# Four scratch places, loads in pieces, and chain steps spaced out in a fused attention and expert kernel

## The chip, the cores and the metric

The kernel runs on the 8 cores of one Trainium2 chip. The 32 sequences are divided evenly, four to a core, and every core runs the same program on its own four without a word to the others. The metric is the device time of one execution in microseconds (us), which ends with the slowest core. Lower is better.

## The reference

One transformer layer on x of shape (B=32, S=256, D=128), in float32:

```python
h = layernorm(x)                       # eps 1e-5, no scale or shift
q, k, v = split_heads(h @ W_qkv + b_qkv)        # H=16 heads of HD=8
dist = clip(j - i, -64, 64) + 64                # 129 relative positions
score = (q/sqrt(8)) . k + (q/sqrt(8)) . rel_emb_k[dist]
attn = softmax(score)
ctx = attn @ v + sum_j attn[i, j] * rel_emb_v[dist]
x = x + ctx @ W_out + b_out
g = layernorm(x)
w = softmax over the two largest of g @ gate    # 8 experts, others 0
x = x + sum_n w[n] * ((silu(g @ w0[n]) * (g @ w1[n])) @ wo[n])   # hidden 256
```

All eight experts are computed for every token; the two weights that are not zero select among them in the sum.

## The kernel before

A core has NB = 4 sequences (in the code, batches) of 256 rows, cut into NC = 2 chunks of 128 query rows. A unit is one chunk of one batch, so there are 8 units; a unit has 8 slots of two heads each; that makes NS = 64 slots, 16 to a batch. Every engine has its own instruction stream, written by hand, with semaphores between them, and all of them step through the slots two at a time (`range(0, SLOTS, 2)`). I call such a step "pair s" after its first slot: pair 8 is slots 8 and 9. The experts (FFN) run in the same loop: from slot 28 (`FFN_SLOT`) to slot 91 one half of one expert of one batch is done per slot, so early pairs have attention alone, and pairs from 64 on have FFN alone.

**What a pair does.** TensorE (PE) multiplies the scores of both slots into the PSUM banks SA and SB (L538) together with the relative logits of the slots six ahead (`LEAD`, L531). Then come the stacked query rows of a later unit where due (L485, L486), the first FFN half (`hidden`, L649 to L651), the first set of transposes of the probabilities (L589, bank PT), an expert's output product (`output`, L664), the second FFN half, the second set of transposes, and last the products of the probabilities with the relative values (L606) and with the values (L623, L626, bank GX). VectorE (DVE) adds bias to scores, takes the row maximum and its negation in a custom instruction (L984, "the score pass"), copies half of the logits to `lrow` (L972), and does the element work of the FFN (L1065, L1071) and the sums over heads (L995). ScalarE (ACT) takes the other half of the logits, the exponentials (L829), and the copy of the transposed probabilities out of PSUM (`take_pT`, L843), which must be done before the next set of transposes can be written to PT.

**The chain.** Around these runs a chain of single steps for each batch, which prepares the next batch ahead of its first slot and finishes a batch behind its last. The tables `PRE` and `POST` set where each step stands: a slot relative to the batch's first slot and a half, which is one of four places in a pair (0 to 3, counted as slot within the pair times two plus the half). On PE place 0 stands ahead of the first transposes, place 1 behind them, place 2 ahead of the second transposes, place 3 behind them; on DVE places 0 and 1 follow the second score pass, place 2 the first FFN half, place 3 the second; on ACT place 0 follows the first exponentials, place 1 the first copy, place 2 the second exponentials, place 3 the second copy. Ahead of a batch: SUMS (statistics of its rows, L930), NORM (normalised rows, L942), ROWS_T (their transposes, L466), PROJECT (the projection of queries and keys, L475), HI_LO (splitting the result for the stacks, L950), the four STACK steps, VALUES (projection of the values, L522, and their eviction on DVE, L962). Behind it: CX0 and CX1 (transposes of the context of each unit, L731), CN_T (transposes of the normalised context, L738), OUT_PROJ (output projection, L745), NORM2 (second layer norm on DVE, L1029), XS (transposes, L753), GATE (gate product, L760), GATE_SUM and WEIGHTS (softmax and weights of the two experts on DVE, L1047 to L1061). All chain products on PE go through one PSUM bank, LX, and each waits until the one before it has been read. `EV_AT`, `CTX_AT` and the FFN's slots are not touched.

**The skewed logits.** The relative logits of a pair of slots are stored to a scratch in DRAM and loaded back along diagonals as a bias of the scores. Both go through SyncE's one queue, `store_logits` (L306) and `load_bias` (L317). In pair s the queue issues the store of pair s/2+3 and the load of pair s/2+2 (counted in pairs), in this order, and a wait ahead of a store keeps all behind it back. The scratch has two places for each of the two chunks; a store reuses the place of the pair before the last:

```python
                if q >= 2:
                    sp.wait_ge(s_br[(q - 2) % 4], 16 * ((q - 2) // 4 + 1))
```

Half a place outside the stored window, the margin, must hold zeros: two margins for chunk 0 are written at the start and two for chunk 1 behind the third store (L326). The same queue loads the rows of batch 1 (L324), the expert weights w0 at slot 1 and w1 at slot 4 (L336), 1 MB each, and wo at slot 16 (L339). GpSimd (POOL) splits w0 and w1, quarter by quarter, into a high and a low part (`split`) in slots 5 to 8 and 10 to 13.

## Time and profile before

| what | value |
|---|---|
| time, median of 3 runs | 290.47 us (289.38 to 291.13) |
| the profiled execution, its own time | 292.25 us |
| its span, from first to last instruction, slowest core (core 1) | 290.4 us |
| spans of the cores | 282.1 to 290.4 us |
| busy share of the span: PE / PE weight loads / DVE / ACT / POOL | 80 / 69 / 61 / 49 / 15 % |
| mean DMA rate of the core | 113 GB/s |

The page shows one execution, on its slowest core. A busy share is a mean over the early pairs, in which the FFN has not begun, and the late ones, in which PE has work nearly all the time; the same digit in the page's 40 slices (of 7.26 us each) is read stage by stage. The clock line gives TensorE's granted clock in tenths of full speed: 5 is the half clock, 1.2 GHz, and 9 nearly the full one, 2.4 GHz.

### The profile page before, as it was taken

What the parts mean: (1) busy time and instruction counts of PE and PEld (TensorE: products, weight loads), DVE (VectorE), ACT (ScalarE), POOL (GpSimd) and SP (SyncE); (2) the same over time, 40 slices, a digit from 0 to 9 for tenths busy, and PEclk for the clock granted to TensorE, in tenths of its full rate; (3) what the DMA queues carried; (4) which work ended last, traced back from release to release, by engine and by line L of the source; (5) the groups of instructions that cost most, each with busy time, mean ns of one, the idle gap of its engine ahead of it and who ended that gap; (6) DMA issues with size and microseconds to landing.
All of it is one profiled execution on the core that took longest, in us unless ns stands there. A gap on an engine that the chain in (4) does not pass through costs nothing.

```text
span 290.4 us, 6767 instructions; the slowest of 8 cores (282.1 to 290.4 us)
## 1 busy us (share of the span) xinstructions
PE 232.0 (80%) x2513; PEld 199.3 (69%) x2513; DVE 177.8 (61%) x599; ACT 141.4 (49%) x299; POOL 43.3 (15%) x63
## 2 busy tenths in 40 slices
...
PEclk9595555557977955597999999999999999999999
...
GB/s 158 213 121 182 226 209 201 211 204 110 111 158 204 112 111 109 108 111 111 109 93 128 110 110 111 131 131 108 160 147 165 0 20 3 2 0 3 20 0 18
DMA packets 42016, 32.97 MB, mean 113 GB/s; under 512 B 1792, under 2 KB 41088, under 8 KB 41856
## 3 DMA queue, kind: packets, MB, share of 16 engines
...
q8 instruction: 20, 0.33, 0.5%
q14 instruction: 12, 0.10, 0.1%
...
## 4 chain that ended last, share of the span: by engine, by line
PE 61%; DVE 15%; issue 9%; DMA 6%; ACT 5%; SPq 1%; POOL 1%; DVEq 0%; ACTq 0%; POOLq 0%
PE gx_b L606 10%; PE pt_b L589 9%; PE gx_b L664 6%; PE gx_b L623 6%; DVE sneg L984 4%; PE h_b L649 4%; DMA bias<-lscr 3%; ACT pT L843 3%; PE sa_b L538 3%; PE h_b L651 3%; PE h_b L650 3%; PE gx_b L626 3%; PE rb_b L664 2%; DMA mown<-ek_win 2%; ACT prob L829 2%
## 5 line engine op out<-in xcount | busy, mean ns | idle before, releaser
L829 ACT ACTIVATE prob<-sneg,nmax 128x256 f32<-128x256 f32 x128 | 57.9, 502 | 21.5 <-DVE nmax L984 21.4
L589 PE MATMUL pt_b<-small_sb,prob 128*128 128x128 f32 x256 | 47.0, 315 | 14.1 <-ACT pT L843 13.9
L984 DVE CUSTOM_DVE_ANT_0 sneg<-sa_b,bias 128x256 f32<-128x256 f32 x64 | 24.5, 420 | 42.1 <-PE sa_b L538 31.7
L589 PEld LDWEIGHTS pt_b<-small_sb,prob 128*128 128x128 f32 x256 | 34.5, 163 | 19.8 <-ACT prob L829 12.6
L843 ACT ACTIVATE pT<-pt_b 128x512 f32<-128x512 f32 x64 | 37.8, 591 | 20.8 <-PE pt_b L589 20.4
L995 DVE TENSOR_TENSOR mown<-gx_b,own 128x1024 f32<-128x1024 f32 x16 | 19.6, 1224 | 29.9 <-PE gx_b L606 29.9
L606 PE MATMUL gx_b<-pT,evt 128*64 128x128 f32 x384 | 32.0, 331 | 3.9 <-ACT pT L843 2.3
L649 PE MATMUL h_b<-xw_hi,w_hi 128*128 128x256 f32 x104 | 34.0, 327 | 0.1
L606 PEld LDWEIGHTS gx_b<-pT,evt 128*64 128x64 f32 x384 | 27.6, 170 | 7.7 <-issue 6.8
L651 PE MATMUL h_b<-xw_hi,w_lo 128*128 128x256 f32 x104 | 29.3, 282 | 0.0
L650 PE MATMUL h_b<-xw_lo,w_hi 128*128 128x256 f32 x104 | 29.2, 281 | 0.0
L664 PE MATMUL gx_b<-wo_sb,ffn 128*128 128x128 f32 x200 | 27.5, 282 | 0.5 <-DVE mown L995 0.4
L538 PE MATMUL sa_b<-qk 32*128 32x256 f32 x64 | 18.6, 372 | 11.1 <-DVE nmax L984 6.9
L664 PEld LDWEIGHTS gx_b<-wo_sb,ffn 128*128 128x128 f32 x200 | 25.2, 197 | 0.9 <-DVE mown L995 0.9
L984 DVE CUSTOM_DVE_ANT_0 sneg<-sb_b,bias 128x256 f32<-128x256 f32 x64 | 24.3, 417 | 0.0
L538 PEld LDWEIGHTS sa_b<-qk 32*128 32x128 f32 x64 | 11.3, 218 | 18.3 <-issue 11.2
L649 PEld LDWEIGHTS h_b<-xw_hi,w_hi 128*128 128x128 f32 x104 | 19.8, 190 | 3.1 <-DVE ffn L1065 0.4
L623 PE MATMUL gx_b<-pT,val 128*32 128x128 f32 x512 | 21.4, 288 | 0.4 <-DVE resid L1083 0.4
L850 ACT ACTIVATE ffn<-h_b 128x512 f32<-128x512 f32 x26 | 15.4, 591 | 10.2 <-PE h_b L651 10.2
L1083 DVE SCALAR_TENSOR_TENSOR resid<-gx_b,wf,resid 128x128 f32<-128x128 f32 x50 | 15.1, 343 | 8.0 <-PE gx_b L664 8.0
L650 PEld LDWEIGHTS h_b<-xw_lo,w_hi 128*128 128x128 f32 x104 | 19.9, 191 | 0.0
L651 PEld LDWEIGHTS h_b<-xw_hi,w_lo 128*128 128x128 f32 x104 | 19.6, 189 | 0.0
...
## 6 DMA issues: line engine op xcount, KB each, us to landing
lscr<-lrow SPq DMA_DIRECT2D x32, 384.0 KB, 3.3
bias<-lscr SPq DMA_DIRECT2D x32, 384.0 KB, 4.6
lscr<-pT SPq DMA_DIRECT2D x4, 256.0 KB, 5.2
pT<-vscr SPq DMA_DIRECT2D x1, 1024.0 KB, 6.2
ffn<-w SPq DMA_DIRECT2D x1, 1024.0 KB, 10.8
wo_sb<-w SPq DMA_DIRECT2D x1, 1024.0 KB, 8.8
...
```

The lines of the kernel that those rows point to most:

```text
L538: return mm(SCORE[s % 2][:, S * i:S * i + S], qk[rows, b % 2, g, 0, P * c:P * c + P], qk[rows, b % 2, g, 1, :], start=True, stop=True)
L589: last = tr(PT[:, S * kc + P * i:S * kc + P * i + P], prob[:, s % 4, i, P * kc:P * kc + P], ident)
L606: last = mm(GX[64 * par:64 * par + 64, P * a:P * a + P], evt[:, c, at, :], pT[:, w % 2, kc, :, 8 * t:8 * t + 8], start=(k == 0), stop=(k = ...
L623: mm(GX[32 * m:32 * m + 32, P * g:P * g + P], val[:, b % 2, kc, 4 * g + m, :], pT[:, w % 2, kc, 4 * g + m, :], start=(kc == 0), stop=False)
L649: mm(o_m, w01_hi[:, i, e, cols], xw_hi[:, b % 2, :], start=True, stop=False)
L650: mm(o_m, w01_hi[:, i, e, cols], xw_lo[:, b % 2, :], start=False, stop=False)
L651: last = mm(o_m, w01_lo[:, i, e, cols], xw_hi[:, b % 2, :], start=False, stop=True)
L664: last = mm(OUTB[k][:, D * c:D * c + D], act_of[j % RING][:, S * m + P * c:S * m + P * c + P], wo_sb[:, e, m, :], start=(m == 0), stop=(m ...
L829: f(prob[:, s % 4, i, :], sneg[:, s % 2, i, :], ACT.Exp, bias=nmax[:, s % 2, i:i + 1], scale=-1.0).then_inc(s_exp, 1)
L843: f(pT[:, w % 2, :, h0:h0 + 5:4, :], PT[:, :].rearrange("p (c h q) -> p c h q", c=NC, h=2), ACT.Copy).then_inc(s_pt, 1)
L984: V.tensor_tensor_reduce(out=sneg[:, s % 2, i, :], in0=SCORE[s % 2][:, S * i:S * i + S], in1=bias[:, q % 4, 2 * (s % 2) + i, col:col + S], ...
L995: V.tensor_tensor(mown[:, 4 * half:4 * half + 4, :, :].rearrange("p a h (e q) -> p (a h) e q", e=2), GX[:, :].rearrange("p (k q) -> p k q" ...
```

## The change

It has two halves. The first is in the DMA queue: the scratch gets four places for each chunk in place of two, so that a store waits only for the load eight pairs earlier; the margins become four for each chunk, those of chunk 0 at the start, those of chunk 1 one a pair in slots 0, 2, 4 and 6; w0 is loaded in four pieces of 256 KB in slots 0 to 6, w1 in slots 8 to 14, wo in slots 18 to 24, one a pair, and GpSimd splits a quarter every second slot (4 to 10 and 12 to 18), each after its own piece. The second half is the two tables. In places (pair relative to the batch's first slot, place in the pair): NORM from pair -14 place 1 to place 0; ROWS_T from -14 place 2 to -12 place 0; PROJECT from -12 place 0 to place 2; HI_LO from -12 place 1 to -10 place 0; VALUES from -2 place 0 to -10 place 2; OUT_PROJ from 24 place 0 to place 1; NORM2 from 24 place 2 to place 3; XS from 24 place 3 to 26 place 1; GATE from 26 place 0 to place 2; GATE_SUM from 26 place 2 to 28 place 0; WEIGHTS from 26 place 3 to 28 place 1. No arithmetic is added or taken away.

```diff
-PRE = {"SUMS": (-16, 0), "NORM": (-14, 1), "ROWS_T": (-13, 0), "PROJECT": (-12, 0), "HI_LO": (-12, 1),
-       "STACK0": (-8, 0), "STACK1": (-8, 0), "STACK2": (-6, 0), "STACK3": (-4, 0), "VALUES": (-2, 0)}
-POST = {"CX0": (14, 0), "CX1": (22, 0), "CN_T": (23, 0), "OUT_PROJ": (24, 0), "NORM2": (25, 0), "XS": (25, 1),
-        "GATE": (26, 0), "GATE_SUM": (27, 0), "WEIGHTS": (27, 1)}
+PRE = {"SUMS": (-16, 0), "NORM": (-14, 0), "ROWS_T": (-12, 0), "PROJECT": (-11, 0), "HI_LO": (-10, 0),
+       "STACK0": (-8, 0), "STACK1": (-8, 0), "STACK2": (-6, 0), "STACK3": (-4, 0), "VALUES": (-9, 0)}
+POST = {"CX0": (14, 0), "CX1": (22, 0), "CN_T": (23, 0), "OUT_PROJ": (24, 1), "NORM2": (25, 1), "XS": (26, 1),
+        "GATE": (27, 0), "GATE_SUM": (28, 0), "WEIGHTS": (28, 1)}
...
-W_SLOT = (1, 4)
-SPLIT_SLOT = (5, 10)
-WO_SLOT = 16
+W_SLOT = (0, 8)
+SPLIT_SLOT = (4, 12)
+WO_SLOT = 18
...
-        lscr = nc.dram_tensor("lscr", [NC, 2, P, 4, PITCH], F32, kind="Internal").ap()
+        lscr = nc.dram_tensor("lscr", [NC, 4, P, 4, PITCH], F32, kind="Internal").ap()
...
-            for i in range(2):
-                sp.dma_start(lscr[0, i, :, :, WIN:PITCH], zv).then_inc(s_lm[0], 16)
+            def margin(c, k):
+
+                cols = (slice(WIN, PITCH), slice(0, P))[c]
+                sp.dma_start(lscr[c, k, :, :, cols], zv).then_inc(s_lm[c][k // 2], 16)
+
+            for k in range(4):
+                margin(0, k)
...
-                if q >= 2:
-                    sp.wait_ge(s_br[(q - 2) % 4], 16 * ((q - 2) // 4 + 1))
+                if q >= 8:
+                    sp.wait_ge(s_br[q % 4], 16 * (q // 4 - 1))
...
-                if q in (0, 4):
-                    sp.wait_ge(s_lm[c], 32)
+                if q in (0, 2, 4, 6):
+                    sp.wait_ge(s_lm[c][q % 4 // 2], 32)
...
-            for i in range(2):
-                sp.dma_start(lscr[1, i, :, :, 0:P], zv).then_inc(s_lm[1], 16)
-
             for slot in range(SLOTS):
                 x_ = slot + LEAD
                 if slot % 2 == 0 and x_ < NS + 2:
                     if x_ < NS:
                         store_logits(x_ // 2)
                     load_bias(x_ // 2 - 1)
-                if slot in W_SLOT:
-                    i = W_SLOT.index(slot)
-                    sp.dma_start(raw_w[i].rearrange("p (n h) -> p n h", n=NE), (w0, w1)[i].rearrange("n e h -> e n h")).then_inc(s_raw[i], 16)
-                if slot == WO_SLOT:
-                    sp.wait_ge(s_part, 16)
-                    sp.dma_start(wo_sb[:, :, :, :], wo.rearrange("n (m p) e -> p n m e", p=P)).then_inc(s_wo_in, 16)
+                if slot in (0, 2, 4, 6):
+                    margin(1, slot // 2)
+                for i in range(2):
+                    k = (slot - W_SLOT[i]) // 2
+                    if slot % 2 == 0 and 0 <= k < 4:
+                        sp.dma_start(raw_w[i][:, 512 * k:512 * k + 512].rearrange("p (n h) -> p n h", n=2),
+                                     (w0, w1)[i].rearrange("n e h -> e n h")[:, 2 * k:2 * k + 2, :]
+                                     ).then_inc(s_raw[4 * i + k], 16)
+                k = (slot - WO_SLOT) // 2
+                if slot % 2 == 0 and 0 <= k < 4:
+                    if k == 0:
+                        sp.wait_ge(s_part, 16)
+                    sp.dma_start(wo_sb[:, 2 * k:2 * k + 2, :, :],
+                                 wo.rearrange("n (m p) e -> p n m e", p=P)[:, 2 * k:2 * k + 2, :, :]
+                                 ).then_inc(s_wo_in, 16)
...
-                if quarter == 0:
-                    gp_.wait_ge(s_raw[i], 16)
+                gp_.wait_ge(s_raw[4 * i + quarter], 16)
...
                 for i in range(2):
-                    if SPLIT_SLOT[i] <= slot < SPLIT_SLOT[i] + 4:
-                        split(i, slot - SPLIT_SLOT[i])
+                    k = (slot - SPLIT_SLOT[i]) // 2
+                    if slot % 2 == 0 and 0 <= k < 4:
+                        split(i, k)
```

The rest of the diff renames the semaphores of the places (`s_lw` from two to four, `s_raw`, `s_lm`) where they are waited for.

How the instructions move is shown at three places. First SyncE's queue, from the store of pair 4's logits on (`lscr<-lrow` is a store of logits, `bias<-lscr` a load, `lscr<-pT` a margin, `resid<-x` the rows of batch 1, `ffn<-w` weights w0; `s_br` counts landed loads, `s_la` and `s_ld` taken logits, `s_lw` landed stores, `s_lm` margins). Before:

```order
L306 DMA lscr<-lrow 512x1x192 [waits s_br0,s_la,s_ld]
L324 DMA resid<-x 128x2x128
L326 DMA lscr<-pT 512x1x128 x2
L306 DMA lscr<-lrow 512x1x192 [waits s_br1,s_la,s_ld]
L317 DMA bias<-lscr 128x4x192 [waits s_lw0]
L336 DMA ffn<-w 128x8x256
L306 DMA lscr<-lrow 512x1x192 [waits s_br2,s_la,s_ld]
```

Now:

```order
L313 DMA lscr<-lrow 512x1x192 [waits s_la,s_ld]
L331 DMA resid<-x 128x2x128
L313 DMA lscr<-lrow 512x1x192 [waits s_la,s_ld]
L324 DMA bias<-lscr 128x4x192 [waits s_lm0_1,s_lw2]
L299 DMA lscr<-pT 512x1x128
L343 DMA ffn<-w 128x2x256
L313 DMA lscr<-lrow 512x1x192 [waits s_la,s_ld]
L324 DMA bias<-lscr 128x4x192 [waits s_lw3]
```

The first two stores no longer name a landed load among their waits, the two margins behind the batch's rows are gone, and one margin and one quarter of the weights stand behind each load.

Second TensorE in pair 22, from the last relative logits of the pair on (L731, now L744, is CX1; L738, now L751, is CN_T; L589, now L602, are the transposes of the probabilities; L522, now L535, is VALUES of batch 2). Before:

```order
L538 MATMUL sb_b<-qk 128x256
L531 MATMUL h_b<-ek,qk 128x192
L731 MATMUL lx_b<-small_sb,cT 128x128 x4
L589 MATMUL pt_b<-small_sb,prob 128x128 x4
L738 MATMUL lx_b<-small_sb,cn 128x128 x2
L589 MATMUL pt_b<-small_sb,prob 128x128 x4
```

Now:

```order
L551 MATMUL sb_b<-qk 128x256
L544 MATMUL h_b<-ek,qk 128x192
L744 MATMUL lx_b<-small_sb,cT 128x128 x4
L602 MATMUL pt_b<-small_sb,prob 128x128 x4
L535 MATMUL lx_b<-wqkv_sb,xnT 128x128 x2
L751 MATMUL lx_b<-small_sb,cn 128x128 x2
L602 MATMUL pt_b<-small_sb,prob 128x128 x4
```

The values' projection has come in between CX1 and CN_T, in the same bank.

Third VectorE. Before, the sums of the gate (`gs`, `gp`) stand in pair 42 ahead of the FFN's product (`ffn<-ffn,h_b`, L1071), and the experts' weights (`wa`, `wb`, `wf`) behind it:

```order
L1065 SCALAR_TENSOR_TENSOR ffn<-ffn,h_b 128x512
L1047 TENSOR_SCALAR gs<-ge 128x2
L1049 RECIPROCAL gp<-gs 128x2
L1051 TENSOR_TENSOR gp<-ge,gp 128x2
L1071 TENSOR_TENSOR ffn<-ffn,h_b 128x512
L1058 TENSOR_SCALAR wa<-small_sb,topf,gp 128x8
L1058 TENSOR_SCALAR wb<-small_sb,topf,gp 128x8
L1058 TENSOR_SCALAR wa<-small_sb,topf,gp 128x8
L1058 TENSOR_SCALAR wb<-small_sb,topf,gp 128x8
L1061 TENSOR_TENSOR wf<-wa,wb 128x16
L995 TENSOR_TENSOR mown<-gx_b,own 128x1024
```

Now they stand in pair 44, between the second score pass (`sneg,nmax<-sb_b`) and the addition of an expert (`resid<-gx_b,wf,resid`):

```order
L999 ISA sneg,nmax<-sb_b,bias 128x256
L999 ISA nmax 128x1
L1062 TENSOR_SCALAR gs<-ge 128x2
L1064 RECIPROCAL gp<-gs 128x2
L1066 TENSOR_TENSOR gp<-ge,gp 128x2
L1073 TENSOR_SCALAR wa<-small_sb,topf,gp 128x8
L1073 TENSOR_SCALAR wb<-small_sb,topf,gp 128x8
L1073 TENSOR_SCALAR wa<-small_sb,topf,gp 128x8
L1073 TENSOR_SCALAR wb<-small_sb,topf,gp 128x8
L1076 TENSOR_TENSOR wf<-wa,wb 128x16
L1098 SCALAR_TENSOR_TENSOR resid<-gx_b,wf,resid 128x128 x2
L1080 SCALAR_TENSOR_TENSOR ffn<-ffn,h_b 128x512
```

All eight come together, in front of the addition and of the pair's FFN steps.

## Rows read from the trace of the kernel before

**Rows 1.** Spans and mean granted TensorE clocks of the cores: two of the eight.

```profile
core 1: 290.4 us, clock 0.853
...
core 3: 282.6 us, clock 0.891
```

**Rows 2.** The page's clock line: granted clock in tenths, 40 slices of 7.26 us.

```profile
PEclk9595555557977955597999999999999999999999
```

**Rows 3.** Timeline of VectorE, 27 to 31.5 us: start, length, engine, line, operation, wait before.

```profile
29.95 0.49 DVE L930 BATCH_NORM_STATS2 stat<-resid 128x6 f32<-128x128 f32 x2 [2.12 <-DMA resid<-x]
```

**Rows 4.** Chain of waits, 24 to 62 us: start, length, what.

```profile
47.00 3.46 issue
...
51.30 0.91 ACT prob L829 x2
```

**Rows 5.** Timeline of SyncE's DMA queue, 25 to 52 us.

```profile
36.80 0.61 SPq L317 DMA_DIRECT2D bias<-lscr  x1
43.08 0.52 SPq L306 DMA_DIRECT2D lscr<-lrow  x1
```

**Rows 6.** Timeline of TensorE, pair 2.

```profile
34.83 0.66 PE L466 MATMUL lx_b<-small_sb,xn 128*128 128x128 f32 x2 [1.30 <-DVE xn L942]
```

**Rows 7.** Timeline of TensorE, then of ScalarE, pair 18.

```profile
89.83 0.66 PE L466 MATMUL lx_b<-small_sb,xn 128*128 128x128 f32 x2 [2.74 <-DVE xn L942]
...
88.57 0.57 ACT L843 ACTIVATE pT<-pt_b 128x512 f32<-128x512 f32 x1
```

**Rows 8.** Timeline of TensorE, pair 14.

```profile
73.62 0.71 PE L522 MATMUL lx_b<-wqkv_sb,xnT 128*128 128x128 f32 x4
76.04 0.66 PE L731 MATMUL lx_b<-small_sb,cT 128*128 128x128 f32 x4 [1.71 <-DVE val L962]
```

**Rows 9.** Timeline of TensorE, pairs 30 and 46.

```profile
133.48 0.96 PE L731 MATMUL lx_b<-small_sb,cT 128*128 128x128 f32 x4 [0.92 <-DVE val L962]
...
188.62 0.66 PE L731 MATMUL lx_b<-small_sb,cT 128*128 128x128 f32 x4 [1.00 <-DVE val L962]
```

**Rows 10.** Timeline of TensorE, pair 24.

```profile
106.15 1.23 PE L745 MATMUL lx_b<-small_sb,xs 128*128 128x128 f32 x4 [0.68 <-ACT qk L814]
...
109.01 1.09 PE L589 MATMUL pt_b<-small_sb,prob 128*128 128x128 f32 x4 [0.78 <-ACT pT L843]
110.53 0.66 PE L753 MATMUL lx_b<-small_sb,cn 128*128 128x128 f32 x2 [0.43 <-DVE cn L1029]
```

**Rows 11.** Timelines of TensorE (pairs 40, 44, 72) and VectorE (between), late half.

```profile
170.09 0.41 PE L753 MATMUL lx_b<-small_sb,cn 128*128 128x128 f32 x2 [1.13 <-DVE cn L1029]
...
177.79 0.28 DVE L1058 TENSOR_SCALAR wa<-small_sb,topf,gp 128x8 f32<-128x8 f32 x1
...
183.01 0.64 PE L623 MATMUL gx_b<-pT,val 128*32 128x128 f32 x16 [0.41 <-DVE resid L1083]
...
263.24 0.41 PE L753 MATMUL lx_b<-small_sb,cn 128*128 128x128 f32 x2 [1.54 <-DVE cn L1029]
```

**Rows 12.** Timelines of TensorE and ScalarE, pairs 20 and 22.

```profile
93.42 1.13 PE L475 MATMUL lx_b<-xnT,wqkv_sb 128*128 128x256 f32 x4
...
95.58 0.57 ACT L843 ACTIVATE pT<-pt_b 128x512 f32<-128x512 f32 x1
...
96.30 0.63 PE L589 MATMUL pt_b<-small_sb,prob 128*128 128x128 f32 x4 [1.31 <-ACT pT L843]
...
102.63 0.44 PE L738 MATMUL lx_b<-small_sb,cn 128*128 128x128 f32 x2 [0.61 <-DVE cn L1010]
```

**Rows 13.** Timeline of ScalarE, pair 8.

```profile
47.88 0.60 ACT L814 ACTIVATE qk<-lx_b 128x512 fp32r<-128x512 f32 x1 [0.26 <-PE lx_b L500]
```

**Rows 14.** The page's DMA issues: KB of one, median us from issue to landing.

```profile
bias<-lscr SPq DMA_DIRECT2D x32, 384.0 KB, 4.6
lscr<-pT SPq DMA_DIRECT2D x4, 256.0 KB, 5.2
...
ffn<-w SPq DMA_DIRECT2D x1, 1024.0 KB, 10.8
```

More of the change, by code:

```diff
@@ L204, in odd_bank, with by_key @@
             return H1 if s + 2 <= FFN_SLOT else PT
-        lscr = nc.dram_tensor("lscr", [NC, 2, P, 4, PITCH], F32, kind="Internal").ap()
+        lscr = nc.dram_tensor("lscr", [NC, 4, P, 4, PITCH], F32, kind="Internal").ap()
         IST = 4 * PITCH
         vscr = nc.dram_tensor("vscr", [3 * P, HD], F32, kind="Internal").ap()
-        def by_key(c, half):
-            return bass.AP(lscr.tensor, (c * 2 + half) * P * IST + P - 1, [[IST - 1, P], [PITCH, 4], [1, WIN]])
+        def by_key(c, i):
+            return bass.AP(lscr.tensor, (c * 4 + i) * P * IST + P - 1, [[IST - 1, P], [PITCH, 4], [1, WIN]])
         def value_windows():
@@ L226, in layer_program @@
         s_part, s_wo_in = sem("s_part"), sem("s_wo_in")
-        s_raw = [sem(f"s_raw{i}") for i in range(2)]
+        s_raw = [sem(f"s_raw{i}") for i in range(8)]
         s_zero, s_mh, s_bz, s_val0 = sem("s_zero"), sem("s_mh"), sem("s_bz"), sem("s_val0")
-        s_lm = [sem(f"s_lm{c}") for c in range(NC)]
+        s_lm = [[sem(f"s_lm{c}_{i}") for i in range(2)] for c in range(NC)]
         s_vscr, s_sign, s_eighth, s_own, s_rsel = (sem(n) for n in ("s_vscr", "s_sign", "s_eighth", "s_own",
@@ L242, in layer_program @@
         s_ld, s_la = sem("s_ld"), sem("s_la")
-        s_lw = [sem(f"s_lw{i}") for i in range(2)]
+        s_lw = [sem(f"s_lw{i}") for i in range(4)]
         s_br = [sem(f"s_br{i}") for i in range(4)]
@@ L660, in output @@
                 if j == 0:
-                    pe.wait_ge(s_wo_in, 16)
+                    pe.wait_ge(s_wo_in, 64)
                 for c in range(NC):
@@ L819, in take_logits @@
                 if q >= 3:
-                    act.wait_ge(s_lw[(q - 3) % 2], 16 * ((q - 3) // 2 + 1))
+                    act.wait_ge(s_lw[(q - 3) % 4], 16 * ((q - 3) // 4 + 1))
                 f(lrow[:, q % 3, 2:4, :], o[:, 0:2 * WIN].rearrange("p (h w) -> p h w", h=2),
```

11 lines of the change are left out of this document (6 added, 5 removed).

## The prediction

> **What bounds the kernel now.** I read the cores first. The execution ends with its slowest core, core 1: 290.4 us at a mean granted clock of 0.853, against 282.6 us at 0.891 for core 3 [rows 1]. The page's clock line says where core 1 loses it: half clock (1.2 of 2.4 GHz) in slices 3 to 8 and 14 to 16, about 22 to 65 and 102 to 123 us, and nearly full after 140 us [rows 2]. So the first half, where there is little FFN work, is where time lies about. There I followed the idle time of TensorE (PE), VectorE (DVE) and ScalarE (ACT) pair by pair ("pair s" is slots s and s+1). A pair is a loop: scores on PE, the score pass on DVE, exponentials and the PSUM copy on ACT, the second group of transposes on PE, the next scores. Work of PE between scores and first transposes lies beside DVE and ACT; work between the two groups of transposes mostly lies in the loop. Three kinds of waits lengthen it.
>
> First, DMA. DVE stood 2.12 us for the rows of batch 1 [rows 3]. Before pair 8 the chain of waits has 3.46 us of "issue": the scores are there, DVE waits for the bias load, and the exponentials start only at 51.30 [rows 4]. The store ahead of that load went out at 43.08, because it reuses the place of the load two pairs earlier, issued at 36.80, and waits until that has landed [rows 5].
>
> Second, chain steps in a pair whose producer is late: PE waited for the normalised rows 1.30 us in pair 2 [rows 6] and 2.74 in pair 18 [rows 7], for the values 1.71, 0.92 and 1.00 in pairs 14, 30 and 46 [rows 8, 9], for a stack's eviction 0.68 and for the normalised residual 0.43 in pair 24 [rows 10], and for the latter 1.13 and 1.54 later [rows 11].
>
> Third, the copy after the transposes, 0.78 [rows 10], which stays.
>
> **The change, part by part.** Each term shifts the scores of core 1; the sum is made on the profiled execution.
>
> Pair 0: the store of pair 4's logits no longer waits for a load, so it and the rows of batch 1 leave some 3 us sooner, and the two margins that followed move away. The 2.12 us wait falls to about 0.2: **-1.9**.
>
> Pair 2: the row transposes leave it. Its second transposes start after 33.5 (34.83 less 1.30) instead of behind wait and 0.66 us of work, part of it pipelined [rows 6]: **-1.7**.
>
> Pairs 4 and 20 take the row transposes in place 0 and the projection in place 2, where it waits for an ACT copy that stands behind the exponentials. In pair 20 the exponentials end at 95.58; copy about 0.4, projection 1.13, so the second transposes start near 97.1 instead of 96.30 [rows 12]: **+0.8**. In pair 4 the same count at half clock gives **+0.3**.
>
> Pair 6: the high parts now stand ahead of an ACT copy (about +0.6); a short bias wait goes (about -0.6). **0**. The values hide in a wait for the copy.
>
> Pair 8: the store of pair 10's bias rows and the load ahead of it leave as soon as logits and the earlier store are there, nearly a pair sooner, so the bias is in place. Next late is ACT's stack eviction, which ended at 48.48 [rows 13]; the exponentials follow it instead of starting at 51.30: **-2.8**.
>
> Pair 14: the values started at 73.62 and CX0 at 76.04; CX0 can now start near 73.9: **-2.1** [rows 8]. Pair 30 alike: 0.92 of wait and 0.6 of work, **-1.5** [rows 9].
>
> Pair 18: without the wait for the rows the second transposes wait for ACT's copy, which ended at 89.14, and start near 89.2; they stood behind the 0.66 us from 89.83, of which some 0.5 is ahead of them, so at about 90.3: **-1.1** [rows 7].
>
> Pair 22: the values now stand between CX1 and CN_T, all in bank LX: context rows, values, their eviction, CN_T, each waiting for the one before. No row shows this wait. Below it costs nothing (hidden behind CN_T's old 0.61) [rows 12], above 1.71 [rows 8]. The eviction here is alone on DVE, so I take **+1.0**.
>
> Pair 24: the output projection moves behind the first transposes; its 0.68 goes and it fills the 0.78 that followed (-1.3). XS leaves with 0.43 of wait and 0.66 of work, but uncovers a copy wait of 0.78 (-0.3) [rows 10]: **-1.6**. Pair 26 takes XS and moves the gate matmul behind it; its old wait pays for that: 0.
>
> From pair 32 on PE is nearly always busy. The values cost pair 38 about +1.3 (their work, a wait like pair 22's behind DVE's FFN step, and the high parts on ACT), and give pair 46 1.6 [rows 9]. XS leaves pairs 40 and 56 with 1.13 of wait and uncovers 0.78 each: -0.7 together [rows 11]. The gate's pair sums and weights, eight small DVE instructions (four of 0.28 us [rows 11]), move two pairs' halves on, ahead of the expert addition of pairs 44 and 60. Behind that addition stands bank GX, for which the context products of pair 44 already waited 0.41 [rows 11]. I get +1.1 and +0.5; ends 0 and 2.2 for one. In the tail XS still waits, for a normalisation that DVE now does after one more FFN step: of 1.54 some 0.4 goes. Together **+0.2**, so the late half gives nothing.
>
> Weights and margins in pieces: 256 KB margins landed in 5.2 us, the 1 MB load in 10.8 [rows 14]. GpSimd's splits of a quarter wait for a quarter, and the last is done long before pair 28 needs it; the output weights arrive by pair 26, needed at 30. Two more margins at the start are on no engine's path unless they delay the first store: 0, above 0.5. SP issues twelve more DMAs, in time in which it waits. In front of each early bias load stand one margin and one piece more; the load has almost two pairs, some 9 us, against 4.6 to land [rows 14], so I cost it at nothing; without that cover terms pair 0 and pair 8 are lost. GpSimd's low parts of batch 1 now follow one split quarter, a pair ahead of their use.
>
> The Trainium skill (DMA: Bandwidth & Descriptors, Rules for kernel authors) speaks against pieces: at least 1 MiB a DMA for maximum bandwidth. The rows agree on rate, four times 5.2 against 10.8; if bandwidth decided, the sum would lose the pair 8 term and end near 283.
>
> Sum: -1.9-1.7+0.8+0.3+0-2.8-2.1-1.5-1.1+1.0-1.6+0.2 = **-10.4 us**. The profiled execution took 292.25 us (span 290.4); 281.85 after. It lies 1.78 above the median 290.47, so the forecast is **280 us**.
>
> **Rivals.** *The clock rises as well.* A price: mean clocks of 0.853 and 0.891 are 85 and 62 us at half clock; those 23 us go with 7.8 us of span [rows 1], at most 0.33 us per us. If 20 of the 44 us at half clock in 22 to 65 become full: -6.6, **273.5 us**. For it: the waits lie just there. Against it: slices 14 to 16 are at half clock with waits of at most about 1 us on PE [rows 2, 10]. The Trainium skill (TensorE: Matmul & The Clock Gate, part 1) says that half rate is the default and activity lifts it, which is this rival; the trace agrees for the tail, not for slices 14 to 16.
>
> *The early loads stay late.* The load of a pair stands in SP's queue behind the next store, which needs the next pair's logits; more places cannot bring it ahead of those, and margin and piece in each of four pairs lengthen the queue. Then pairs 0 and 8 give nothing (+4.7) and a wait of 0.6 returns in two pairs: **286 us**. It decides if a bias load takes over 9 us to land.
>
> *Slower: the clock falls in pairs 14 to 22 and 28 to 32.* Those stretches, 72 to 101 and 123 to 140 us, are mostly at full clock now [rows 2]. Values, CN_T and the projection set new PE waits in pairs 20 and 22, and less matmul work stands between them. At 0.33 us, some 31 us more at half clock eat the gain; all 45 would cost 15, **295 us**, about 292 for three quarters. Against it: the sum of PE's waits shrinks.
>
> **Numbers.** Forecast 0.49, clock rises 0.20, loads stay late 0.21, clock falls 0.10. The forecast's own range, from the ends above, is 277 to 284.5. From 272.5 to 287.5 it leaves out most of the slower rival and the edges of the second and third. Half a per cent, about 1.5 us, is what a measurement here can tell: faster 0.84, same 0.08, slower 0.08.
>
> **What would show it.** In the changed profile: no DVE wait for rows between pairs 0 and 2; no gap before the score pass of pair 8, stores leaving SP right after logits; no PE wait at CX0 of pairs 14, 30 and 46, at XS of pairs 26 and 42; new ones at CN_T of pairs 22 and 38 and at the context products of pair 44. Pair 32 should begin 10 us sooner and the rest last as long as before. I am wrong if pair 8 still starts late, if pairs 20 and 22 grow by over 3 us, or if the clock line differs much before 140 us.

## The result and the profile after

The changed kernel takes 279.6 us (median of 4 runs, 279.09 to 280.47) against 290.54 us for the kernel before (median of 4, 289.38 to 291.13): a ratio of 0.9637 with a 95% interval of 0.959 to 0.9685. Ratios here and below leave out the runs in the chip's slower state, medians do not. The forecast was 280.0. The profiled execution took 279.09 us, its slowest core 277.3. Spans and clocks of three cores after, as in [rows 1]:

```profile
core 0: 277.3 us, clock 0.865
core 1: 271.5 us, clock 0.906
...
core 3: 274.2 us, clock 0.899
```

Core 1, the slowest before at 290.4 us, is now the fastest at 271.5; core 0 is the last. Which core is last is partly chance, so I compare all eight: the middle (median) span went from 284.6 to 274.2 us, which is 10.4 less. The page's clock line after, now of core 0, against [rows 2]:

```profile
PEclk9575565577779755799999999999999999999999
```

Half clock is still there, mostly in slices 3 to 7 and in 14 and 15 (counted from 0, as in the prediction). The forecast's waits are read next. VectorE after, pairs 0 and 8 (start, length, engine, line, operation, what ended the idle time before):

```profile
28.60 0.49 DVE L945 BATCH_NORM_STATS2 stat<-resid 128x6 f32<-128x128 f32 x2 [0.74 <-DMA resid<-x]
...
43.56 0.42 DVE L999 CUSTOM_DVE_ANT_0 sneg<-sa_b,bias 128x256 f32<-128x256 f32 x1 [1.91 <-PE sa_b L551]
```

The rows of batch 1 are waited for 0.74 us, not 2.12 [rows 3], and the score pass of pair 8 waits 1.91 us for its scores on TensorE and no longer for a bias load [rows 4]. That is core 0. On core 5 it still begins only when the bias load has landed, 1.55 us after its scores are there:

```profile
45.98 0.42 DVE L999 CUSTOM_DVE_ANT_0 sneg<-sa_b,bias 128x256 f32<-128x256 f32 x1 [2.93 <-issue]
```

Before, every core waited for the bias at pair 8, by 1.2 to 4.3 us beyond the scores (middle of the eight cores 1.8). After, four cores wait 0.5 to 1.6 us and four not at all (middle 0.25). Ahead of pair 6 this wait was 1.1 in the middle and is gone on all cores. SyncE's queue after (`lscr<-pT` is a margin):

```profile
31.79 0.67 SPq L299 DMA_DIRECT2D lscr<-pT  x1
...
35.45 0.53 SPq L313 DMA_DIRECT2D lscr<-lrow  x1
38.87 0.36 SPq L324 DMA_DIRECT2D bias<-lscr  x1
...
40.84 0.53 SPq L313 DMA_DIRECT2D lscr<-lrow  x1
41.47 0.67 SPq L324 DMA_DIRECT2D bias<-lscr  x1
...
44.83 0.53 SPq L313 DMA_DIRECT2D lscr<-lrow  x1
```

A store now leaves whenever logits are there, and the load of pair 10 follows at once, at 41.47. The load of pair 8 does not: it leaves at 38.87, 3.4 us behind the store ahead of it, though its own logits had landed at 36.42. The first loads of chunk 1 wait for that chunk's margins (`s_lm`), which the change moved from behind the third store into slots 0 to 6. The second of them was issued at 31.79 and landed at 38.82. The first of the queue's waits from 25 to 50 us says the same (who waited for what, us in total, times, longest):

```profile
SPq L323 <- DMA lscr<-pT: 5.4, 2, 2.9
```

On all eight cores this load leaves 0.05 us after the margin has landed, and 1.3 to 3.4 us after its own logits have. TensorE after, pairs 14, 20, 22 and 30:

```profile
67.66 0.63 PE L744 MATMUL lx_b<-small_sb,cT 128*128 128x128 f32 x4 [0.37 <-ACT cT L871]
...
85.79 1.10 PE L488 MATMUL lx_b<-xnT,wqkv_sb 128*128 128x256 f32 x4 [1.78 <-ACT xnT L815]
...
93.22 1.04 PE L535 MATMUL lx_b<-wqkv_sb,xnT 128*128 128x128 f32 x4 [0.19 <-DVE cn L1025]
94.78 0.69 PE L751 MATMUL lx_b<-small_sb,cn 128*128 128x128 f32 x2 [0.52 <-DVE val L977]
...
121.12 0.60 PE L744 MATMUL lx_b<-small_sb,cT 128*128 128x128 f32 x4
```

CX0 of pair 14 waits 0.37 us for the context instead of 1.71 for the values [rows 8], and that of pair 30 for nothing [rows 9]. The projection of pair 20 waits 1.78 us for the copy behind the exponentials. In pair 22 values and CN_T stand one behind the other in bank LX, with waits of 0.19 and 0.52. TensorE in the late half, pairs 38, 42, 44 and the tail:

```profile
149.39 0.44 PE L751 MATMUL lx_b<-small_sb,cn 128*128 128x128 f32 x2 [0.52 <-DVE val L977]
...
159.81 0.38 PE L766 MATMUL lx_b<-small_sb,cn 128*128 128x128 f32 x2
...
170.58 0.64 PE L636 MATMUL gx_b<-pT,val 128*32 128x128 f32 x16 [1.68 <-DVE resid L1098]
...
250.54 0.41 PE L766 MATMUL lx_b<-small_sb,cn 128*128 128x128 f32 x2 [1.42 <-DVE cn L1044]
```

CN_T of pair 38 waits for the values, XS of pair 42 has lost its wait of 1.13, and that in the tail kept 1.42 of 1.54 [rows 11]. The context products of pair 44 wait 1.68 us for VectorE's addition, 0.41 before [rows 11]. VectorE shows why:

```profile
168.25 0.17 DVE L1062 TENSOR_SCALAR gs<-ge 128x2 f32<-128x2 f32 x1
...
169.83 0.17 DVE L1076 TENSOR_TENSOR wf<-wa,wb 128x16 f32<-128x16 f32 x1
169.93 0.60 DVE L1098 SCALAR_TENSOR_TENSOR resid<-gx_b,wf,resid 128x128 f32<-128x128 f32 x2
```

From the first gate sum at 168.25 to the addition at 169.93 the eight small instructions take 1.68 us, and the addition, which frees bank GX, stands behind them.

How long a pair takes is read on VectorE's timeline, from the first score pass of a pair to that of the next. The table has the median over the eight cores, and beside it the prediction's term:

| pair | before | after | difference | term |
|---|---|---|---|---|
| start of pair 0 | 24.65 | 25.95 | +1.30 | 0 |
| 0 | 4.65 | 3.35 | -1.30 | -1.9 |
| 2 | 6.50 | 4.90 | -1.60 | -1.7 |
| 4 | 5.80 | 5.35 | -0.45 | +0.3 |
| 6 (ends with the score pass of pair 8) | 5.55 | 4.45 | -1.10 | -2.8 |
| 14 | 5.45 | 3.30 | -2.15 | -2.1 |
| 18 | 6.95 | 4.90 | -2.05 | -1.1 |
| 20 | 6.05 | 6.60 | +0.55 | +0.8 |
| 22 | 3.85 | 5.00 | +1.15 | +1.0 |
| 24 | 9.20 | 6.50 | -2.70 | -1.6 |
| 26 | 9.20 | 8.00 | -1.20 | 0 |
| 28 | 6.50 | 6.00 | -0.50 | 0 |
| 30 | 7.45 | 5.10 | -2.35 | -1.5 |
| from pair 32 to the end | 150.95 | 151.75 | +0.80 | +0.2 |
| of it: 38 | 5.30 | 6.50 | +1.20 | +1.3 |
| of it: 40 and 56 | 15.75 | 14.30 | -1.45 | -0.7 |
| of it: 44 | 6.40 | 8.05 | +1.65 | +1.1 |
| of it: 46 | 6.75 | 5.10 | -1.65 | -1.6 |
| of it: 60 | 5.90 | 7.20 | +1.30 | +0.5 |

On core 1 itself pair 6 went from 7.3 to 3.7 us. What pair 0 loses, the later start takes: the score pass of pair 2 starts at 29.4 us before and at 29.2 after. (Medians of parts don't add up to the median of the whole.)

### The profile page after: what moved, and what is told of

Read it like the earlier page. It is cut to its first block, busy times and chain, and to the rows that moved or that the text cites. A ratio compares the mean times of both kernels' runs of the same rounds, so it can differ in the third digit from the quotient of the medians.

```text
span 277.3 us, 6781 instructions; the slowest of 8 cores (271.5 to 277.3 us)
## 1 busy us (share of the span) xinstructions
PE 230.0 (83%) x2513; PEld 197.8 (71%) x2513; DVE 180.1 (65%) x599; ACT 139.8 (50%) x299; POOL 43.5 (16%) x63
## 4 chain that ended last, share of the span: by engine, by line
PE 65%; DVE 10%; ACT 9%; issue 8%; DMA 5%; SPq 1%; DVEq 0%; ACTq 0%
PE gx_b L619 11%; PE pt_b L602 9%; PE gx_b L677 6%; PE gx_b L636 6%; PE h_b L662 5%; ACT pT L858 4%; PE h_b L664 3%; PE h_b L663 3%; ACT prob L842 3%; PE sa_b L551 3%; PE gx_b L639 3%; PE rb_b L677 2%; DVE sneg L999 2%; DMA mown<-ek_win 2%; DMA resid<-x 2%
## 5 line engine op out<-in xcount | busy, mean ns | idle before, releaser
L602 PE MATMUL pt_b<-small_sb,prob 128*128 128x128 f32 x256 | 46.2, 310 | 8.9 <-ACT pT L858 8.6
L602 PEld LDWEIGHTS pt_b<-small_sb,prob 128*128 128x128 f32 x256 | 33.6, 160 | 14.6 <-ACT prob L842 9.6
L619 PE MATMUL gx_b<-pT,evt 128*64 128x128 f32 x384 | 31.4, 326 | 6.5 <-ACT pT L858 4.7
L619 PEld LDWEIGHTS gx_b<-pT,evt 128*64 128x64 f32 x384 | 27.0, 167 | 10.4 <-issue 8.5
L663 PE MATMUL h_b<-xw_lo,w_hi 128*128 128x256 f32 x104 | 29.2, 281 | 0.0
L664 PE MATMUL h_b<-xw_hi,w_lo 128*128 128x256 f32 x104 | 29.2, 281 | 0.0
L551 PE MATMUL sa_b<-qk 32*128 32x256 f32 x64 | 18.7, 377 | 10.4 <-DVE nmax L999 6.2
L677 PE MATMUL gx_b<-wo_sb,ffn 128*128 128x128 f32 x200 | 26.6, 276 | 0.4 <-DVE mown L1010 0.4
L677 PEld LDWEIGHTS gx_b<-wo_sb,ffn 128*128 128x128 f32 x200 | 24.3, 192 | 0.6 <-DVE mown L1010 0.6
```

What stands on the lines that cost most here:

```text
L551: return mm(SCORE[s % 2][:, S * i:S * i + S], qk[rows, b % 2, g, 0, P * c:P * c + P], qk[rows, b % 2, g, 1, :], start=True, stop=True)
L602: last = tr(PT[:, S * kc + P * i:S * kc + P * i + P], prob[:, s % 4, i, P * kc:P * kc + P], ident)
L619: last = mm(GX[64 * par:64 * par + 64, P * a:P * a + P], evt[:, c, at, :], pT[:, w % 2, kc, :, 8 * t:8 * t + 8], start=(k == 0), stop=(k = ...
L663: mm(o_m, w01_hi[:, i, e, cols], xw_lo[:, b % 2, :], start=False, stop=False)
L664: last = mm(o_m, w01_lo[:, i, e, cols], xw_hi[:, b % 2, :], start=False, stop=True)
L677: last = mm(OUTB[k][:, D * c:D * c + D], act_of[j % RING][:, S * m + P * c:S * m + P * c + P], wo_sb[:, e, m, :], start=(m == 0), stop=(m ...
```

## The experiments

Ratios are against the kernel before, run on the same chip beside each (three chips, on which it took 290.54, 290.27 and 289.24 us). Changes of pairs are medians over the cores, as above, against the kernel that the edit starts from; for the two halves and for the fill in the kernel before they are against the kernel before.

**The DMA half alone: the changed kernel with the tables of before.**

```diff
-PRE = {"SUMS": (-16, 0), "NORM": (-14, 0), "ROWS_T": (-12, 0), "PROJECT": (-11, 0), "HI_LO": (-10, 0),
-       "STACK0": (-8, 0), "STACK1": (-8, 0), "STACK2": (-6, 0), "STACK3": (-4, 0), "VALUES": (-9, 0)}
-POST = {"CX0": (14, 0), "CX1": (22, 0), "CN_T": (23, 0), "OUT_PROJ": (24, 1), "NORM2": (25, 1), "XS": (26, 1),
-        "GATE": (27, 0), "GATE_SUM": (28, 0), "WEIGHTS": (28, 1)}
+PRE = {"SUMS": (-16, 0), "NORM": (-14, 1), "ROWS_T": (-13, 0), "PROJECT": (-12, 0), "HI_LO": (-12, 1),
+       "STACK0": (-8, 0), "STACK1": (-8, 0), "STACK2": (-6, 0), "STACK3": (-4, 0), "VALUES": (-2, 0)}
+POST = {"CX0": (14, 0), "CX1": (22, 0), "CN_T": (23, 0), "OUT_PROJ": (24, 0), "NORM2": (25, 0), "XS": (25, 1),
+        "GATE": (26, 0), "GATE_SUM": (27, 0), "WEIGHTS": (27, 1)}
```

> Only the DMA half of the change, with the two tables of before. Theory A (the prediction's sum, read on core 1): pair 0 gives 1.9, pair 8 gives 2.8 and the short bias wait of pair 6 gives 0.6, so 5.3 us: about 285.2 us. Theory B (read from the trace after, over all cores): the bias and row waits are long on some cores only; the middle core gains 1.3 in pair 0 and about 1.1 to 1.5 in pairs 4 and 6, and gives 1.3 back because the first score pass starts later, behind four margins instead of two: 1 to 2 us, about 289 us, with the slowest core gaining most.

Measured: 286.67 us, ratio 0.9852 (0.9785 to 0.992). Pair 0 loses 1.0, pair 4 1.35, pair 6 1.05 us, and the start is 2.0 later. It lies between the two theories: 3.9 of the 10.9 us by the medians, 1.5 of 3.6% by the ratios. But by pair 32 more than half of the gain in this profile (2.7 of 5.0 us) lies in pairs 14 to 30, whose steps this half does not touch; TensorE spends 17.0 us of them at half clock, not 25.6. That part goes with the clock.

**The tables alone, in the kernel before** (the same lines the other way round).

```diff
-PRE = {"SUMS": (-16, 0), "NORM": (-14, 1), "ROWS_T": (-13, 0), "PROJECT": (-12, 0), "HI_LO": (-12, 1),
...
+PRE = {"SUMS": (-16, 0), "NORM": (-14, 0), "ROWS_T": (-12, 0), "PROJECT": (-11, 0), "HI_LO": (-10, 0),
...
```

> Only the two tables moved, with the two places, margins and whole weights of before. Theory A: the terms of pairs 2, 4, 14, 18, 20, 22, 24, 30 and of the late half, together 5.1 us: about 285.4 us. Theory B: the pair times of the changed kernel minus those of before, median over the cores, at the same pairs and with pairs 26 and 28, where the clock rose: 9 to 10 us, about 281 us; the DMA waits in pairs 0 and 6 stay as before.

Measured: 285.22 us, ratio 0.9845 (0.9787 to 0.9904), near the 285.4 of the prediction's terms, though not term by term: pair 2 loses 0.8 (1.7 forecast), pair 20 gains 2.05 (0.8), and pair 26 loses 1.15 (0). Pair 14 changes by -2.15, 18 by -2.05, 22 by +1.2, 24 by -2.75, 30 by -2.35, 38 by +1.2, 44 by +1.7, 46 by -1.65: these belong to the tables. Pairs 4 and 6 are not shorter (+0.85, +0.65): what they lose in the changed kernel belongs to the DMA half. The two halves make 5.3 and 3.9 of the 10.9 us by the medians, 1.55 and 1.5 of 3.6% by the ratios: they nearly add up.

**The weights whole.**

```diff
-W_SLOT = (0, 8)
-SPLIT_SLOT = (4, 12)
-WO_SLOT = 18
+W_SLOT = (1, 4)
+SPLIT_SLOT = (5, 10)
+WO_SLOT = 16
...
-                gp_.wait_ge(s_raw[4 * i + quarter], 16)
+                if quarter == 0:
+                    gp_.wait_ge(s_raw[i], 16)
```

> The changed kernel, but the three weights loaded whole (1 MB each) in their old slots, with the old slots of the splits; places, margins and tables as changed. If pieces are what keeps the early bias loads short: pairs 4 to 8 grow by 1 to 3 us on the slower cores, 281 to 282.5 us. If only the places matter: 279.6 us, within 0.5. If few large transfers are better than many small ones (the rule on size): faster, 278 us.

Measured: 284.39 us, ratio 0.9791 (0.9719 to 0.9862); pairs 4 and 6 grow by 1.9 and 1.05 us. The interval lies clear of that of the changed kernel (0.959 to 0.9685) and overlaps that of the tables alone, so without the pieces the other parts of the DMA half are worth little.

**The old wait ahead of the stores, everything else as changed.**

```diff
-                if q >= 8:
-                    sp.wait_ge(s_br[q % 4], 16 * (q // 4 - 1))
+                if q >= 2:
+                    sp.wait_ge(s_br[(q - 2) % 4], 16 * ((q - 2) // 4 + 1))
```

> The changed kernel with the old wait put back in front of the stores: each waits until the load two pairs earlier has landed, though it has a place of its own. Pieces, margins and tables as changed. If this wait is what the four places remove (the prediction's terms for pairs 0 and 8): pairs 0 to 6 grow by 2 to 4.5 us, 281.5 to 284 us. If the pieces alone shorten the early loads and the wait costs nothing beside them: 279.6 us.

Measured: 280.2 us, ratio 0.9665 (0.9624 to 0.9706), not to be told from the changed kernel. Pair 0 grows by 1.55 us, of which a start 0.85 sooner gives half back, and pairs 6 and 8 don't grow. How that can be is read from the DMA issues of each core (middle of the eight cores; the wait is that of the score pass for the bias, beyond its scores):

| us | before | weights whole, four places | pieces, old wait | changed |
|---|---|---|---|---|
| load of pair 6 leaves | 35.2 | 31.6 | 34.0 | 31.5 |
| from there to landing | 6.6 | 9.4 | 4.8 | 6.7 |
| wait for it | 1.1 | 2.2 | 0 | 0 |
| load of pair 8 leaves | 42.0 | 42.9 | 40.1 | 39.1 |
| from there to landing | 4.9 | 4.5 | 4.8 | 4.6 |
| wait for it | 1.8 | 1.4 | 0.6 | 0.25 |

Before, the load of pair 8 leaves right behind a store that waits for the load of pair 6, as the prediction has it. With the four places that wait is gone, but the second margin of chunk 1 holds the load, in both kernels with four places and free stores; and with the old wait put back the margin still lands last on seven cores of eight, as the load of pair 6 lands some 3 us sooner there than before. So the old wait costs the load of pair 8 little, 0.3 us in the middle, because the margin holds it as well. With whole weights the margin itself comes late; SyncE's queue on core 2 there, 25 to 50 us:

```profile
SPq L323 <- DMA lscr<-pT: 5.6, 1, 5.6
```

The loads of weights beside these transfers, on core 3 from 28 to 50 us (count, KB of one, median us to landing), with whole weights:

```profile
ffn<-w SPq DMA_DIRECT2D x1, 1024.0 KB, 10.0
```

The changed kernel:

```profile
ffn<-w SPq DMA_DIRECT2D x4, 256.0 KB, 6.4
```

The Trainium skill (DMA: Bandwidth & Descriptors, Rules for kernel authors) says that transfers of all engines run on the same 16 DMA engines and interleave there. The rows fit that: beside the megabyte the load of pair 6 takes 9.4 us, beside pieces 6.7. Not tried were: large pieces at the later places, so whether the size of a piece counts or that the bytes come later and spread over four pairs stays open; and four places with the margins of chunk 1 early, as before the change, which might let the load of pair 8 leave up to 2 us sooner (from the landing of its logits to its leaving it is 2.2 in the middle).

**The values back in the pair ahead of their batch.**

```diff
-       "STACK0": (-8, 0), "STACK1": (-8, 0), "STACK2": (-6, 0), "STACK3": (-4, 0), "VALUES": (-9, 0)}
+       "STACK0": (-8, 0), "STACK1": (-8, 0), "STACK2": (-6, 0), "STACK3": (-4, 0), "VALUES": (-2, 0)}
```

> The changed kernel with the values' projection back in the pair ahead of its batch (pair -2, place 0). Pairs 14, 30 and 46 get their wait for the values back (+2.1, +1.5 to 2.3, +1.6 to 1.7), pairs 22 and 38 lose the one behind the values (-1.0 to -1.2 each): by the prediction's terms +2.9, by the pair times of the changed trace +3.8; 282.5 to 283.4 us. If the gain in those pairs came from the clock and not from the wait: less than 1 us.

Measured: 284.07 us, ratio 0.9771 (0.9715 to 0.9826). Pair 14 +2.0, 30 +1.7, 46 +1.65; 22 -1.2, 38 -1.2: the terms of this move, one by one. What lies beyond their sum, pairs 18 and 20 with +1.25 and +1.6, differs in length with the clock (below): pairs 14 to 30 have 20.4 us at half clock here, 13.6 in the changed kernel.

**The values half a place on, behind the second transposes.**

```diff
-       "STACK0": (-8, 0), "STACK1": (-8, 0), "STACK2": (-6, 0), "STACK3": (-4, 0), "VALUES": (-9, 0)}
+       "STACK0": (-8, 0), "STACK1": (-8, 0), "STACK2": (-6, 0), "STACK3": (-4, 0), "VALUES": (-9, 1)}
```

> The changed kernel with the values' projection of the next batch half a place further on: pair -10, place 3, behind the second transposes, in place of place 2. If pairs 22 and 38 are long because the normalised context's transposes wait for the values' eviction in the same bank: both lose 1.0 to 1.2 us, 277.0 to 277.8 us. If it is only the values' own work on TensorE: no change. Rival: the eviction now stands in front of the output projection's bank and of VectorE's sums over heads, and pair 24 or 26 takes back as much: 279.6 us.

Measured: 280.45 us, ratio 0.9662 (0.9595 to 0.9729): no difference in time. Pair 38 loses all of its 1.2 us and pair 40 gains 0.3; pair 22 loses only 0.25. TensorE in pair 22 of this kernel:

```profile
95.91 0.44 PE L751 MATMUL lx_b<-small_sb,cn 128*128 128x128 f32 x2 [0.19 <-DVE cn L1025]
...
97.47 1.22 PE L535 MATMUL lx_b<-wqkv_sb,xnT 128*128 128x128 f32 x4
```

CN_T no longer waits for the values (0.19 us, for the context rows), but the values now stand behind the second transposes, right ahead of the next scores. So the wait in bank LX is the cause in pair 38; in pair 22 the values' work itself costs most of it. Pairs 6, 8, 18 and 28 were 0.55 to 0.7 longer in this profile, which hides the gain; why these differ is not settled.

**The gate's sums and weights earlier.**

```diff
-        "GATE": (27, 0), "GATE_SUM": (28, 0), "WEIGHTS": (28, 1)}
+        "GATE": (27, 0), "GATE_SUM": (27, 1), "WEIGHTS": (27, 1)}
```

> The changed kernel with the gate's pair sums and weights two pairs' halves earlier: both at pair 26 place 3 in place of pair 28 places 0 and 1. If pairs 44 and 60 are long (by 1.7 and 1.3) because eight small instructions stand ahead of the expert's addition: both get most of it back, 276.8 to 277.8 us. Rival: VectorE now waits in pair 42 for ScalarE's exponential behind the second copy, so that its sums over heads come late and pair 42 or 44 is as long as before: 279.6 us.

Measured: 278.87 us, ratio 0.9609 (0.9563 to 0.9655). Pairs 44 and 60 lose 1.7 and 1.3 us, just what they had gained, and pairs 42 and 58 gain 0.9 each: for these pairs the cause is shown, and the rival takes some 60% back. The late half goes from 151.75 to 150.6. The total alone would not show it, as its interval overlaps that of the changed kernel.

**Two margins later.**

```diff
-            for k in range(4):
+            for k in range(2):
                 margin(0, k)
...
             sp.dma_start(resid[:, 1, :, :], x_v[1]).then_inc(s_x[1], 16)
+            for k in range(2, 4):
+                margin(0, k)
```

> The changed kernel with the third and fourth margin of chunk 0 written behind the third store and the rows of batch 1 instead of at the start. If the two additional margins at the start are what makes the first score pass start 1.3 us later (25.95 against 24.65, middle of the cores): it starts about 1 us sooner, 278.3 to 279 us. If the later start is scatter between executions: 279.6 us. Rival: the two margins now stand ahead of the store of pair 6 and of the second bias load: pair 2 or 4 grows by about 1 us.

Measured: 282.29 us, ratio 0.9733 (0.9676 to 0.979). The start is 0.55 us sooner, but pairs 0 and 2 grow by 0.8 and 0.9: the rival. Pair 20 takes 8.2 us and not 6.6, as five cores and not three are at half clock for much of it. Over all profiles the first score pass starts at 24.65, 25.2, 25.3 and 25.4 with two margins ahead of it and at 25.15 to 26.6 (middle 25.9) with four, so the two are worth about 0.6 us and the rest of the 1.3 is scatter.

**Useless matmuls where TensorE waits, in the changed kernel.** They write a bank that is empty until pair 28.

```diff
+FILL = range(4, 28, 2)
...
+                if slot in FILL:
+                    for _ in range(2):
+                        mm(H0[:, :], sel[:, 0, :], sel[:, :, :].rearrange("p g m -> p (g m)"), start=True, stop=True)
```

> The changed kernel with two additional matmuls of 512 columns, of no use, into an empty bank behind the first transposes of pairs 4 to 26, where TensorE waits for ScalarE (24 in all, about 0.43 us each at half clock, 0.21 at full). Nothing else changes. If the rest of the early time is lost to the half clock, which rises with TensorE's work: the pairs at half clock (20, 24, 26, 28: 8.2, 7.9, 9.4, 7.3 against 6.6, 6.5, 8.0, 6.0) become as short as those at full clock, mean clock from 0.90 to 0.93 or more, 274 to 277 us. If the clock does not follow this: 280 to 282 us by the added work.

Measured: 272.16 us, ratio 0.9351 (0.93 to 0.9403). Busy times by stretch of the changed kernel (core 0: stretch, its length, then PE, PE loads, DVE, ACT, POOL, the granted clock, DMA share, GB/s):

```profile
40.00:60.00 20.00, 16.06 (x117) 12.88 (x116) 8.63 (x30) 11.23 (x24) 9.37 (x10) 0.57 0.79 231
60.00:80.00 20.00, 14.91 (x184) 12.08 (x182) 9.32 (x40) 10.68 (x24) 5.87 (x7) 0.74 0.49 145
80.00:100.00 20.00, 15.02 (x189) 12.06 (x190) 11.02 (x42) 13.19 (x30) 2.00 (x2) 0.84 0.65 167
```

and with the fill (core 1, its slowest):

```profile
40.00:60.00 20.00, 15.16 (x119) 12.24 (x120) 8.01 (x31) 11.21 (x25) 8.75 (x9) 0.74 0.86 231
60.00:80.00 20.00, 14.53 (x218) 11.22 (x216) 11.94 (x47) 13.56 (x29) 7.21 (x9) 1.00 0.57 167
80.00:100.00 20.00, 15.82 (x221) 12.60 (x216) 12.36 (x45) 12.77 (x28) 2.20 (x3) 1.00 0.74 198
```

On these two cores the clock from 60 to 100 us goes from 0.74 and 0.84 to 1.00 (2.4 GHz throughout), while TensorE is busy as long, as each matmul is shorter. Pairs 10, 12 and 16 lose 1.25, 1.6 and 2.15 us. The page's clock line with the fill:

```profile
PEclk9675569669999997999999999999999999999999
```

After slice 8 half clock is gone but for one slice at 7. This agrees with the Trainium skill (TensorE: Matmul & The Clock Gate, part 1), by which half rate is the default and activity lifts it.

**The same fill in the kernel before.**

```diff
+FILL = range(4, 28, 2)
...
+                if slot in FILL:
+                    for _ in range(2):
+                        mm(H0[:, :], sel[:, 0, :], sel[:, :, :].rearrange("p g m -> p (g m)"), start=True, stop=True)
```

> The kernel before with the same two useless matmuls in pairs 4 to 26, and nothing else. If part of the change's gain is the clock, the fill takes that part away: at full clock the pairs of the two kernels differ by about 5 to 6 us (14: 2.1, 18: 1.0, 24: 1.6, 30: 1.6, 0 to 6: 4.5; less 20, 22 and 26: 2.2, the later start 1.3, the late half 0.9), so 277 to 278.5 us against 272.2 for the changed kernel with fill. If the change gains by waits alone, whatever the clock: its whole 10.9 us remain, 283 us.

Measured: 282.71 us, ratio 0.9778 (0.9741 to 0.9814). With the fill in both, the change is worth 10.5 us by the medians (4.3% by the ratios), without it 10.9 (3.6%). The total is thus the one expected of waits alone. But the fill did not bring the two kernels to the same clock, so the total cannot decide. By stretch, middle of the eight cores, in us:

| | before | changed | before, fill | changed, fill |
|---|---|---|---|---|
| pairs 0 to 12 | 45.7 | 41.3 | 43.2 | 37.3 |
| of it at half clock (1.2 GHz) | 36.8 | 31.2 | 28.5 | 18.4 |
| pairs 14 to 30 | 62.9 | 55.8 | 55.1 | 51.7 |
| of it at half clock | 25.6 | 13.6 | 5.1 | 3.4 |

In pairs 14 to 30 the fill leaves both kernels almost wholly at full clock, and there the change is worth 3.4 us, where it was worth 7.1 without: about 3.7 us of its gain there go with the clock, 12 us less at half clock. In pairs 0 to 12 the fill lifts the clock of the changed kernel by more, and that makes up the total again (5.9 us against 4.4). At full clock pair 24 differs by -1.7, 30 by -1.65, 18 by -1.5, near the terms, and 26 by +0.85, where the term was 0.

**Four matmuls a pair instead of two, from pair 2.**

```diff
-FILL = range(4, 28, 2)
+FILL = range(2, 28, 2)
...
-                    for _ in range(2):
+                    for _ in range(4):
```

> The changed kernel with four useless matmuls instead of two, in pairs 2 to 26. If more work lifts the clock further in pairs 2 to 12 (still at half clock in most cores with two): 270 us. If two were enough and the rest is only in the way: 273 to 275 us, as two more cost 0.43 us a pair at full clock, part of it in waits.

Measured: 269.34 us, ratio 0.9301 (0.9274 to 0.9328): against two matmuls pairs 4 to 10 lose 3.5 us more, pair 2 gains 1.0, and pairs 0 to 12 have 11.2 us at half clock, not 18.4. So more work did lift the clock further.

**The fill in pairs 0 to 26 with both moves.**

```diff
+FILL = range(0, 28, 2)
...
+                if slot in FILL:
+                    for _ in range(2):
+                        mm(H0[:, :], sel[:, 0, :], sel[:, :, :].rearrange("p g m -> p (g m)"), start=True, stop=True)
...
-       "STACK0": (-8, 0), "STACK1": (-8, 0), "STACK2": (-6, 0), "STACK3": (-4, 0), "VALUES": (-9, 0)}
+       "STACK0": (-8, 0), "STACK1": (-8, 0), "STACK2": (-6, 0), "STACK3": (-4, 0), "VALUES": (-9, 1)}
...
-        "GATE": (27, 0), "GATE_SUM": (28, 0), "WEIGHTS": (28, 1)}
+        "GATE": (27, 0), "GATE_SUM": (27, 1), "WEIGHTS": (27, 1)}
```

> The changed kernel with the two useless matmuls in pairs 0 to 26, the values' projection in place 3 and the gate's sums and weights at pair 26 place 3, together. With the clock kept up, the moves show by themselves: 272.2 less 1.4 (pairs 42, 44, 58, 60) and less 0.9 to 2.0 (pairs 38, 40 and 22): 269 to 270 us. If the values' move costs in pairs 22 to 26 what it gives in pair 38: 271 us.

Measured: 268.57 us, ratio 0.9274 (0.9245 to 0.9303), below the changed kernel and below the fill alone (272.16), but not to be told from four matmuls a pair. With the clock kept up the moves show by themselves: pair 38 -1.2, 40 +0.25, 42 +0.9, 44 -1.7, 58 +0.9, 60 -1.2, 22 -0.35; the late half goes from 151.9 to 149.7 us. Four matmuls together with the moves were not tried.

## Why the prediction held, and where its steps did not

The total was right: -10.4 us was forecast, the middle core lost 10.4 and the median time 10.9. That it fits so well is partly luck, as errors of some 3 us either way cancel. Up to the score pass of pair 14 the terms make -6.1 us and 3.7 came; in pairs 14 to 30 they make -4.5 and 7.1 came, about 3.7 of it by the clock; the late half took 0.8 and not 0.2. Of the steps:

- **Pairs 2, 14, 30, 46, 20, 22, 38: right in size, and all but pair 22 in cause.** Waits for late producers went, two new ones came, each within 0.3 us, but for pair 30, where 0.7 more goes with the clock (-1.65 with the fill in both). In pair 22 most of the cost is the values' own work and not, as forecast, the wait behind them. Pair 2 needs both halves: the tables alone give it 0.8, the DMA half alone nothing.
- **Pair 8: the step "leave as soon as logits and the earlier store are there" failed.** The load leaves when the second margin of chunk 1 has landed, 2.2 us (middle) after its logits have; the prediction counted these margins as queue length and not as something the load waits for. The wait for the bias fell from 1.8 to 0.25 us on the middle core, by 3.5 on core 1, on which -2.8 was read, so the pair lost 1.1. And the places alone did not bring it: with whole weights the margin lands later, the load of pair 6 takes 9.4 us, and the gain is gone. The pieces, whose cost the prediction put "at nothing" with a loss as the other end, are worth 4.8 us by the medians (284.39 against 279.6; ratios 0.9791 and 0.9637).
- **Pair 4: the sign failed**, -0.45 and not +0.3. The tables alone lengthen it by 1.0, but the bias wait ahead of pair 6, which ends this stretch, was 1.1 us on the middle core, where the prediction had 0.6, and went whole.
- **Pair 0: right in cause, mis-sized**: -1.3 on the middle core, and 0.74 us of the wait for the rows stays on core 0. The two margins at the start, put at 0 with 0.5 above, cost about 0.6; with scatter the start was 1.3 later, so that nothing was left of pair 0's gain when pair 2 began.
- **Pairs 18, 24, 26, 28: mixed with the clock.** With the fill in both kernels pairs 18 and 24 give 1.5 and 1.7 (1.1 and 1.6 forecast), pair 28 nothing, and pair 26 costs 0.85: its old wait did not pay for XS and the gate. Without fill pair 24 lost 1.0, pair 26 2.0 and pair 28 0.6 us more than that, as most cores stood at half clock there for less time. So the rival that the clock rises, given 0.20, came in part, and with it the prediction's own sign of being wrong, a clock line that differs before 140 us: half clock in pairs 14 to 30 fell from 25.6 to 13.6 us, and the middle of the mean clocks rose from 0.877 to 0.902. On core 0 pairs 24 and 26 stayed at half clock and took 7.9 and 9.4 us, not 6.5 and 8.0, which made it the slowest. The price of "at most 0.33 us per us" fits: 12 us less at half clock for 3.7 us here, and with the fill 22 us less (span 274.2 at 0.902 to 266.7 at 0.942, middle of the cores) for 7.5.
- **Late half: the sign was right, two sizes were not.** Pairs 44 and 60 grew by 1.65 and 1.3 us, not 1.1 and 0.5: eight small instructions in a chain take 1.68 us, and all of it delayed the bank. Pairs 40 and 56 without XS gave 1.45 and not 0.7, so less was uncovered than the copy waits of 0.78 each that were forecast. XS in the tail gave 0.1, not 0.4. So +0.8, not +0.2.
- The rival of late loads (286) did not come, though its condition, a bias load of over 9 us, was met once the weights were whole. That of a falling clock (292 to 295) did not come: the clock rose.
